# Spectral mixing from float32 products to three products of 16-bit pieces, in a near and a far half

## What was changed

The sums are held as a float16 piece and a bfloat16 rest, even and odd tokens apart; the tables are scaled to at most 2048, and held in the same two kinds of pieces. Each product of float32 becomes three: table high by sum high, table low by sum high, table high by sum low. ScalarE rounds the sums, VectorE makes the rests; ranges 2 and 3 go through a float32 tile first. The mixing is split: segments 0 to 2 follow the pair's filtered sums, segment 3 is issued inside the next pair, before its range 2. The add to x, with the scale taken out, comes after the first half pair of the next group. GpSimd scales and splits the tables in the horizontal passes, after VectorE and TensorE have found the largest element of the tables there between lines 1 and 14.

```diff
+    conv_passes(nc, m, lines, 2, "h", ends, pieces)
...
+        sums_hi = sb("sp_sums_hi", [P, 2, 2, 2, T // 2], F16)
+        sums_lo = sb("sp_sums_lo", [P, 2, 2, 2, T // 2], BF16)
+        whole = sb("sp_whole", [P, 2, SPAN])
...
                     for r in range(SPANS):
+                        if done and b == 0 and r == 2:
+                            far_mix(*((g, j - 1) if j else (g - 1, KP - 1)))
                         taken(y_c[r], 1)
...
-                    for some in ((2, 1, 0), (3,)):
-                        if some == (3,):
-                            pe.wait_ge(y_c[2], 2 * pairs)
-                            pe.wait_ge(y_c[3], 2 * pairs)
-                        for n in range(2):
-                            for seg in some:
-                                lo, cnt = SEGMENTS[seg]
-                                for par in range(2):
-                                    mm = nc.tensor.matmul(out_of(lo, cnt, par), m.mix[:, 2 * j + n, SCALES - 1 - seg, par, :], sums[:, n, :, lo + par:lo + cnt:2],
+                def mix(g, j, some):
+                    for n in range(2):
+                        for seg in some:
+                            lo, cnt = SEGMENTS[seg]
+                            for table, sums in ((m.mix_hi, sums_hi), (m.mix_lo, sums_hi), (m.mix_hi, sums_lo)):
+                                for par in range(2):
+                                    mm = nc.tensor.matmul(out_of(lo, cnt, par), table[:, 2 * j + n, SCALES - 1 - seg, par, :],
+                                                          sums[:, n, :, par, lo // 2:(lo + cnt) // 2], start=False, stop=False, skip_group_check=True)
...
+                def far_mix(g, j):
+                    pairs = g * KP + j + 1
+                    pe.wait_ge(lo_ok[2], 2 * pairs)
+                    pe.wait_ge(lo_ok[3], 2 * pairs)
+                    mix(g, j, (3,)).then_inc(far_mixed, 1)
...
-                                nc.scalar.copy(sums[:, :, b, summed(r)], y_ps[r][:, :, :]).then_inc(y_c[r], 1)
+                                nc.scalar.copy(summed(sums_hi, b, r), by_parity(y_ps[r])).then_inc(hi_ok[r], 1)
...
+                            if b == 0 and done:
+                                act.wait_ge(far_mixed, g * KP + j)
+                            for r, source in ((2, whole), (3, shared[done % 2])):
+                                act.wait_ge(y_c[r], done + 1)
+                                nc.scalar.copy(summed(sums_hi, b, r), by_parity(source)).then_inc(hi_ok[r], 1)
...
+                            for r in range(2):
+                                dve.wait_ge(hi_ok[r], done + 1)
+                                nc.vector.tensor_tensor(summed(sums_lo, b, r), by_parity(y_ps[r]), summed(sums_hi, b, r), ALU.subtract).then_inc(y_c[r], 1)
                             dve.wait_ge(p_c, done + 1)
-                            for r, op in ((2, ALU.add), (3, ALU.subtract)):
+                            for r, op, made in ((2, ALU.add, whole), (3, ALU.subtract, shared[done % 2])):
                                 dve.wait_ge(y_ok[r], done + 1)
-                                nc.vector.tensor_tensor(sums[:, :, b, summed(r)], y_ps[r][:, :, :], shared[done % 2][:, :, :], op).then_inc(y_c[r], 1)
+                                nc.vector.tensor_tensor(made[:, :, :], y_ps[r][:, :, :], shared[done % 2][:, :, :], op).then_inc(y_c[r], 1)
+                            for r, source in ((2, whole), (3, shared[done % 2])):
+                                dve.wait_ge(hi_ok[r], done + 1)
+                                nc.vector.tensor_tensor(summed(sums_lo, b, r), by_parity(source), summed(sums_hi, b, r), ALU.subtract).then_inc(lo_ok[r], 1)
+                            if b == 0 and j == 0 and g:
+                                add(g - 1)
...
+    def vector(self, dve, n):
+        if 1 <= n <= 2 * SCALES:
+            k = n - 1
+            nc.vector.tensor_reduce(self.sizes[:, k:k + 1], (m.plus, m.minus)[k // SCALES][:, k % SCALES, :], axis=AX.X, op=ALU.max,
+                                    apply_absolute_value=True).then_inc(self.size_ok, 1)
...
+    def pool(self, pool):
+        pool.wait_ge(self.scale_ok, 1)
+        ar = m.ar[:, :, :].rearrange("p i k -> p (i k)")
+        link(nc.gpsimd.tensor_scalar(ar, ar, self.scale[:, 0:1], None, ALU.mult))
         for i in range(SCALES):
+            for mats in (m.plus, m.minus):
+                link(nc.gpsimd.tensor_scalar(mats[:, i, :], mats[:, i, :], self.scale[:, 0:1], None, ALU.mult))
             for par, op in ((0, ALU.add), (1, ALU.subtract)):
-                nc.gpsimd.tensor_tensor(m.mix[:, :, i, par, :], m.plus[:, i, :].rearrange("p (k e) -> p k e", e=C),
-                                        m.minus[:, i, :].rearrange("p (k e) -> p k e", e=C), op)
+                whole = self.table[par][:, :].rearrange("p (k e) -> p k e", e=C)
+                link(nc.gpsimd.tensor_tensor(self.table[par][:, :], m.plus[:, i, :], m.minus[:, i, :], op))
+                link(nc.gpsimd.tensor_copy(m.mix_hi[:, :, i, par, :], whole))
+                link(nc.gpsimd.tensor_tensor(m.mix_lo[:, :, i, par, :], whole, m.mix_hi[:, :, i, par, :], ALU.subtract))
```

More of the change, by code:

```diff
@@ L619, in horizontal_passes, with horizontal_lines @@
 def horizontal_passes(nc, m):
+    with ExitStack() as ctx:
+        pieces = MixPieces(nc, m, ctx)
+        horizontal_lines(nc, m, pieces)
+def horizontal_lines(nc, m, pieces):
     lines = ColumnLines(m)
@@ L627, in _ @@
                     src = m.rows[HALF[0], hp::2, p::2, PADP:PADP + 1].rearrange("c r g a -> c g (r a)")
-                    nc.gpsimd.tensor_copy(lines.token(0, 0, hp, p), src)
+                    nc.gpsimd.tensor_copy(lines.token(0, 0, hp, p), src).then_inc(pieces.edge_ok, 1)
+            pool.wait_ge(pieces.edge_ok, 4)
+            pieces.pool(pool)
             pool.wait_ge(saved, n)
             lines.store(nc.gpsimd.tensor_copy, lines.at(W // 2 - 1, 1), W // 2 - 1, 1)
-    conv_passes(nc, m, lines, 2, "h", ends)
+    conv_passes(nc, m, lines, 2, "h", ends, pieces)
 def layernorm_stage(nc, m, out_piece, tag, extra=None, by_token=None):
@@ L1077, in spectral_stage @@
         late = [sb(f"sp_late{k}", [P, PIECES16, 2, SPANS, 2, C], F16) for k in range(2)]
-        sums = sb("sp_sums", [P, 2, 2, T])
+        sums_hi = sb("sp_sums_hi", [P, 2, 2, 2, T // 2], F16)
+        sums_lo = sb("sp_sums_lo", [P, 2, 2, 2, T // 2], BF16)
+        whole = sb("sp_whole", [P, 2, SPAN])
         shared = [sb(f"sp_shared{k}", [P, 2, SPAN]) for k in range(2)]
@@ L1083, in spectral_stage @@
         o_ps = pb("sp_o", [P, 2, 2, T // 4])
-        (u_ok, apart_ok, ar_set, zero, ut_ok, ut_hi, ut_c, p_ok, p_c, ar_ok, mix_ok, o_c) = (sem("st_" + n) for n in (
-            "u", "apart", "taps_stacked", "zeroed", "ut", "ut_high", "ut_taken", "shared", "shared_taken", "ar_done", "mixed", "added"))
+        (u_ok, apart_ok, ar_set, zero, ut_ok, ut_hi, ut_c, p_ok, p_c, ar_ok, near_mixed, far_mixed, o_c) = (sem("st_" + n) for n in (
+            "u", "apart", "taps_stacked", "zeroed", "ut", "ut_high", "ut_taken", "shared", "shared_taken", "ar_done", "near_mixed", "far_mixed", "added"))
+        hi_ok = [sem(f"st_high{r}") for r in range(SPANS)]
+        lo_ok = [sem(f"st_low{r}") for r in range(SPANS)]
         late_in = [sem(f"st_late_in{k}") for k in range(2)]
@@ L1109, in parts_at, with summed, by_parity @@
             return [(g + 1, TURN_AT.index(j))] if j in TURN_AT and g + 1 < G else []
-        def summed(r):
-            return slice(r * SPAN, (r + 1) * SPAN)
+        def summed(sums, b, r):
+            return sums[:, :, b, :, r * SPAN // 2:(r + 1) * SPAN // 2].rearrange("p n a i -> p n i a")
+        def by_parity(tile):
+            return tile[:, :, :].rearrange("p n (i a) -> p n i a", a=2)
         with nc.Block() as block:
@@ L1237, in autoregressive, with near_mix @@
                     mm.then_inc(ar_ok, 1)
-                def mixed(g, j):
+                def mix(g, j, some):
[6 more added lines that the diff above has]
+                                                          sums[:, n, :, par, lo // 2:(lo + cnt) // 2], start=False, stop=False, skip_group_check=True)
+                    return mm
+                def near_mix(g, j):
                     pairs = g * KP + j + 1
@@ L1242, in mixed @@
                     pe.wait_ge(y_c[1], 2 * pairs)
-                    for some in ((2, 1, 0), (3,)):
-                        if some == (3,):
-                            pe.wait_ge(y_c[2], 2 * pairs)
-                            pe.wait_ge(y_c[3], 2 * pairs)
-                        for n in range(2):
-                            for seg in some:
-                                lo, cnt = SEGMENTS[seg]
-                                for par in range(2):
-                                    mm = nc.tensor.matmul(out_of(lo, cnt, par), m.mix[:, 2 * j + n, SCALES - 1 - seg, par, :], sums[:, n, :, lo + par:lo + cnt:2],
```

(103 more changed lines are left out.)

## The computation

```python
def _compute_spectral(u, sigma, phi, Mpp, Mpm):
    U_plus, U_minus = _stu_conv(phi, u, PADDED_SL)      # each: (b, sl, K, d), K = 16 causal filters
    s = sigma ** SIGMA_POW
    out = jnp.einsum('btkd,k,kde->bte', U_plus, s, Mpp)
    out = out + jnp.einsum('btkd,k,kde->bte', U_minus, s, Mpm)
    return out
...
def _stu(u, sigma, phi, Mu, Mpp, Mpm):
    return _compute_spectral(u, sigma, phi, Mpp, Mpm) + _compute_ar_u(Mu, u)
T = x.shape[1]
outs = []
for i, frac in enumerate((1, 2, 4, 8)):
    xi = x[:, :T // frac]
    si = _stu(xi, sigma, phi, M_u[i], M_phi_plus[i], M_phi_minus[i])
    si = jnp.pad(si, ((0, 0), (0, T - si.shape[1]), (0, 0)))
    outs.append(si)
...
return jnp.sum(stacked * weights, axis=-1)
```

## Where the time went without the edit

| | |
|---|---|
| median of 3 runs | 1355.03 us (1342.0 to 1357.3) |
| span of the profiled execution | 1354.7 us |
| mean granted TensorE clock of it | 0.950 |
| TensorE matmul busy | 1232.9 us (91%) |
| TensorE weight load busy | 921.4 us (68%) |
| VectorE busy | 516.3 us (38%) |
| ScalarE busy | 551.3 us (41%) |
| GpSimd busy | 190.8 us (14%) |

### Its profile

How to read it: one execution, slowest core, us unless ns; L and a number is a source line. 1 busy time by engine, 2 the same in 40 slices (tenths; PEclk the granted TensorE clock), 3 DMA queues, 4 the chain that set the end, 5 groups by cost and what they waited for, 6 DMA issues and landing times. The chain is left out here.

```text
span 1354.7 us, 33586 instructions
## 1 busy us (share of the span) xinstructions
PE 1232.9 (91%) x14858; PEld 921.4 (68%) x14858; DVE 516.3 (38%) x877; ACT 551.3 (41%) x1063; POOL 190.8 (14%) x207
## 2 busy tenths in 40 slices
PE   8999989888888698899979999999999999988786
PEld 5323338777777577778757768777876888866564
DVE  3992114112111476677741222112221212156662
ACT  2997754323567444344442222222222222242351
POOL 4100003960000322122222000100100000003000
PEclk9688999999999799899989999999999999999977
DMA  5900000000000133311150000000000000032002
GB/s 116 127 1 1 1 1 5 1 1 1 1 1 1 31 80 85 90 49 45 31 137 5 17 1 1 9 10 1 1 9 9 1 2 1 2 66 60 1 1 63
DMA packets 63630, 36.21 MB, mean 27 GB/s; under 512 B 31326, under 2 KB 62110, under 8 KB 63486
## 3 DMA queue, kind: packets, MB, share of 16 engines
q1 hardware_dynamic: 63101, 32.99, 11.4%
q10 hardware_dynamic: 384, 1.07, 0.3%
HBM read 22.38 MB, written 2.21 MB: 18 GB/s over the span
## 5 line engine op out<-in xcount | busy, mean ns | idle before, releaser
L1311 DVE TENSOR_TENSOR sp_sums<-sp_y,sp_shared 128x512 f32<-128x512 f32 x128 | 88.5, 692 | 339.4 <-PE sp_y L1184 330.9
L1286 ACT COPY sp_sums<-sp_y 128x512 f32<-128x512 f32 x128 | 74.9, 586 | 303.8 <-PE sp_y L1184 302.9
L1184 PE MATMUL sp_y<-hankel,sp_ut 128*64 128x256 f16 (+1 forms) x1536 | 141.9, 272 | 0.0
L1251 PE MATMUL sp_o<-sp_sums,mix 128*64 128x128 f32 (+2 forms) x1024 | 123.7, 388 | 0.0
L1180 PE MATMUL sp_y<-hankel,sp_late 128*64 128x256 f16 (+1 forms) x1024 | 114.9, 273 | 0.0
L1168 PE MATMUL sp_y<-hankel_sum,sp_ut 128*64 128x512 f16 x768 | 113.5, 382 | 0.0
L1168 PE MATMUL sp_y<-hankel,sp_ut 128*64 128x512 f16 x768 | 113.2, 381 | 0.0
L1180 PEld LDWEIGHTS sp_y<-hankel,sp_late 128*64 128x64 f16 x1024 | 77.8, 108 | 36.3 <-issue 10.7
L1184 PEld LDWEIGHTS sp_y<-hankel,sp_ut 128*64 128x64 f16 x1536 | 100.8, 109 | 0.3
L503 PE MATMUL convv<-runningv,toeplitz 128*128 128x128 f32 x610 | 83.8, 284 | 12.6 <-DVE runningv L523 12.6
L1251 PEld LDWEIGHTS sp_o<-sp_sums,mix 128*64 128x64 f32 x1024 | 76.8, 135 | 23.1 <-issue 16.8
(11 more groups left out here) (343 smaller groups left out, 2087.4 us busy)
## 6 DMA issues: line engine op xcount, KB each, us to landing
hankel<-phi_rows SPq DMA_DIRECT2D x32, 160.0 KB
hankel_sum<-phi_rows SPq DMA_DIRECT2D x32, 128.2 KB, 3.3
win_xt<-normed SPq DMA_DIRECT2D x64, 56.0 KB, 2.6
ex_w<-in_L_ffn_weight SPq DMA_DIRECT2D x1, 2080.0 KB
m_plus<-in_L_ffn_M_phi_plus SPq DMA_DIRECT2D x2, 1024.0 KB, 14.3
m_minus<-in_L_ffn_M_phi_minus SPq DMA_DIRECT2D x2, 1024.0 KB, 16.9
sp_late<-sp_ut SPq DMA_DIRECT2D x32, 64.0 KB, 2.1
out<-x SPq DMA_DIRECT2D x8, 256.0 KB, 3.8
```

The lines of the kernel that those rows point to most:

```text
L1184: mm = nc.tensor.matmul(out[HALF[a], :, P + a:SPAN], ut[g % 2][:, hu, b, s, a, :], m.hankel[:, hf, some, CORNER:CORNER + P - a], start=Fal ...
L1251: mm = nc.tensor.matmul(out_of(lo, cnt, par), m.mix[:, 2 * j + n, SCALES - 1 - seg, par, :], sums[:, n, :, lo + par:lo + cnt:2], start=Fal ...
L1286: nc.scalar.copy(sums[:, :, b, summed(r)], y_ps[r][:, :, :]).then_inc(y_c[r], 1)
L1311: nc.vector.tensor_tensor(sums[:, :, b, summed(r)], y_ps[r][:, :, :], shared[done % 2][:, :, :], op).then_inc(y_c[r], 1)
```

## A guess before measuring

TensorE was taken to bound the rewritten stage. From 1355 us, 23 us saved in mixing, plus 3 us for an exposed far mixing and 2 us charged in the horizontal passes, gave 1337 us, range 1319 to 1355.

## On the chip

The changed kernel takes 1690.54 us (median of 4 runs, 1687.8 to 1695.2), the kernel before 1353.65 us on the same chips (4 runs). The ratio is 1.25, 95% interval 1.2433 to 1.2568: slower by about 337 us, where 18 us less had been forecast.

The account below looks back on a forecast made before the run.

Parts of the forecast that it names:

- the cost of the pieces: Spectral stage: VectorE goes from two operations of 0.69 us per half pair to six, 4.2 us, fitting within 5.4 us of products.
- The slower ending that the prediction named: Spectral stage: alternating ScalarE and VectorE chain stalls TensorE 1.2 us a pair, 38 us; about 1375 us; slower by over 1%: 0.13.
- The mixing: TensorE, spectral stage: a pair's mixing falls from 3.64 to 2.9 us, saving 0.7 us per pair, 23 us in all.
- The 128-column matmuls: TensorE mixing, 24 per pair: 0.027 us each if they scale down, 0.055 us if weight loads hold them.
- for which 3 us had been charged: Spectral stage's end: few stalls on the far half's rests, but a far mixing of some 3 us exposed once.
- the splitting of the tables: Horizontal passes, 115 us: some 33 GpSimd operations, about 80 us, start some 30 us in and barely fit; 2 us charged.

## Afterwards

### Why the prediction was wrong

**The main cause.** The change made the kernel 337 us slower because the operations that split the sums into 16-bit pieces store element by element in turn into two rows 1024 bytes apart. They took 2.4 to 2.8 us for 512 elements a partition, where the operations before took 0.59 (ScalarE) and 0.69 us (VectorE). With the same pieces stored in token order instead, they took 0.58 to 0.69 us and the kernel 1329 us, a ratio of 0.981 (0.973 to 0.988) to the kernel before; with the layout kept and each row written through, 1319 us, 0.974 (0.967 to 0.981). So the order in which these operations go through the elements decides between 25% slower and 1 to 3% faster.

**The step that failed** is the cost of the pieces: the prediction put VectorE's six operations of a half pair at 0.69 us each, 4.2 us in all, and let them fit beside 5.4 us of products. That price came from a row whose stores were neighbours in float32; the new ones are not, which the views in the diff (token index outside, parity inside) say. Four of the six took 2.45 us, the other two 0.68 and 0.86 us: 11.3 us by their mean lengths. ScalarE's five operations of a half pair, two more than before, were given no price at all; by their mean lengths they came to 11.5 us (four of 2.5 to 2.8 and one of 0.77 us). Neighbouring operations overlap a little, so the engines' busy time was 10.7 and 9.9 us a half pair (686 and 631 us over 64). Both are about twice the 5.4 us of products, and each waits for the other, so that a half pair took 13.0 us (831 over 64). From there follow 272 us of TensorE waits, and 63 us more busy time: 93 us lost at the lower clock that TensorE was granted between its waits (0.85 against 1.00 over the stage), less 30 us by which the new mixing shortened TensorE's work at full clock. Together that is 335 of the stage's 341 us. With the stores in order the price of 0.69 us held, and so did the fit.

**The slower ending that the prediction named,** ScalarE and VectorE falling behind TensorE, is what came, but it was put at 1.2 us a pair and 1375 us; it was 272 / 32 = 8.5 us a pair of waiting. The prediction gives no working for its 1.2 us, and they stand beside operations that it priced at 0.69 us.

**What held,** once the stores were put in order. The mixing was forecast at 2.9 us a pair instead of 3.64 and took 2.85 us in the pair read: 32 x 0.79 = 25 us against the 23 forecast, and the stage shrank from 490 to 461 us. The 128-column matmuls, forecast between 0.027 and 0.055 us, took 0.030 us each. With the mixing split into a near and a far half, TensorE has one wait of 0.9 us on the rests, at the stage's end, for which 3 us had been charged, though VectorE and ScalarE do all the added operations. The whole took 1319 to 1329 us where 1337 had been forecast.

**The horizontal passes** were charged 2 us for the splitting of the tables and paid none. First the row of VectorE's line operation in the kernel before, then that after (minimum, median, maximum ns; first and last start):

```profile
L523 DVE SCALAR_TENSOR_TENSOR runningh<-convh,conv_bias,addedh x61: 351/352/352, 326.4 to 440.4; 128x128 f32<-128x128 f32 x61
```

```profile
L523 DVE SCALAR_TENSOR_TENSOR runningh<-convh,conv_bias,addedh x61: 350/351/352, 328.3 to 442.3; 128x128 f32<-128x128 f32 x61
```

114.0 us from the first line to the last in both, with 70 us of GpSimd work and eight reductions on VectorE beside it. The splitting, which was to fit barely, ended at 425.4 us, 17 us before the last line.

**What stays open** is why the jump costs so much more in 16 bits than in 32. The jump alone in float32 raised the operations only to 1.07 us; 16-bit elements 4 bytes apart, with no jump, took 0.74 us; with the rows 1104 bytes apart instead of 1024 the operations stayed as slow (2.82 and 2.51 us). The two properties act together. From how far a jump on it costs was not tried. On VectorE the rests also read the pieces in that order, so its 2.45 us are not the stores' alone; ScalarE's operations read neighbours, and there the stores are all that jumps. Nor is it the two engines writing at once: the stage's first copy took 2.44 us while VectorE stood idle.

### What to carry to other kernels

Price an eviction by the order of its stores as well as by its shape and engine: look at the innermost dimension of the output's view, and when it steps to another row while the elements are 16 bits wide, take no price from a row with neighbouring stores. Turn such a view around, so that the stores run on and the float32 reads take the step of two (0.59 to 0.68 us here), or leave the step to the matmul's read at 4 bytes (no cost here). When small operations move onto two engines in a chain, the question is whether their sum stays below TensorE's work in the same round, and one operation at close to four times its price settles that.

### What the runs showed of the hardware

- 512 elements a partition stored in turn into two rows: in 16 bits 2.5 to 2.8 us on ScalarE and 2.45 us on VectorE at 1024 bytes between the rows, 2.5 to 2.9 and 2.51 to 2.55 us at 1104 bytes; 1.07 us in float32 on both at 2048 bytes. The Trainium skill, "Vector Engine (DVE) Microarchitecture Reference", section 5.2, lists 4-byte words only: 1.05 ns per element in order, 1.71 ns with an output that hops 4 KiB at every element, a rise of 0.66 ns. The float32 run agrees: (1074 - 692) / 512 = 0.75 ns. Its 16-bit counterpart, (2449 - 687) / 512 = 3.4 ns more with one input jumping too, is in no row of that table.
- A matmul that reads 16-bit columns at steps of 8 bytes took twice as long as at steps of 4 (0.43 against 0.22 us for four of 256 columns), at the same clock. In float32 steps of 8 bytes cost little: 3.64 us a mixing, against 3.46 from neighbours. The Trainium skill, "Advanced Engine Details and Errata", section "Memory Cachelines", asks for at least two hits on a line of 16 bytes to absorb the memory's latency; steps of 8 bytes have two, and here the 16-bit read ran at half speed, so for this read the measurement decides.
- Operations that do not jump were also slower while others jumped: ScalarE's float32 copy of the shared part had a mean of 765 ns in the changed kernel, and 585 ns with the same pieces in token order. No run isolates which of the other engine's accesses does that.
